# Products of a triangular inverse: the second head's results moved to the other column half of the TensorE array

**Trace summary.** One profiled execution on the slowest core, in us unless ns is written; L12 is line 12 of the kernel. 1 busy time (PEld: TensorE's weight loads), 2 busy tenths in 40 slices (PEclk: granted clock), 3 DMA queues, 4 the chain that ended last, 5 costly groups with the idle time before them and its releaser, 6 DMA issues. The chain is left out here.

```text
span 433.5 us, 15258 instructions; the slowest of 8 cores (431.0 to 433.5 us)
## 1 busy us (share of the span) xinstructions
PE 374.9 (86%) x6598; PEld 280.9 (65%) x6598; DVE 273.1 (63%) x562; ACT 172.3 (40%) x350; POOL 157.4 (36%) x227
## 2 busy tenths in 40 slices
PE   2769889899799799799799899999998979999785
PEld 2346768778668668668668668764845665656554
DVE  4347776895786786786786786534469323594234
ACT  3434234135135135244244212222324781546923
POOL 1429565794193193193293295001002000021020
PEclk9788999999999999999999999959999988999999
DMA  7893000000000000000000000000001010010100
GB/s 181 234 272 105 5 3 3 2 3 5 2 3 5 3 4 3 2 3 3 3 3 4 2 3 3 5 2 0 2 0 26 0 26 2 0 27 0 27 2 18
DMA packets 8726, 10.76 MB, mean 25 GB/s; under 512 B 1194, under 2 KB 6740, under 8 KB 8660
## 3 DMA queue, kind: packets, MB, share of 16 engines
q1 hardware_dynamic: 8660, 9.79, 8.5%
HBM read 8.53 MB, written 0.20 MB: 20 GB/s over the span
## 5 line engine op out<-in xcount | busy, mean ns | idle before, releaser
L844 ACT ACTIVATE b_ysb<-b_wk 128x512 f32<-128x512 f32 x40 | 23.9, 599 | 65.7 <-PE b_wk L466 65.7
L466 PE MATMUL b_wk<-b_td,b_em 64*64 64x64 f32 x1280 | 46.7, 221 | 2.3 <-DVE b_em L1015 2.0
L466 PEld LDWEIGHTS b_wk<-b_td,b_em 64*64 64x64 f32 x1280 | 41.6, 135 | 5.5 <-DVE b_em L1015 4.3
L1287 POOL TENSOR_TENSOR b_mt<-b_mt,b_em 128x192 f32<-128x192 f32 x48 | 39.6, 824 | 14.0 <-DVE b_em L1015 13.9
L451 PE MATMUL b_lv<-b_kq,b_kr 64*64 64x64 f32 x1536 | 36.6, 227 | 3.8 <-issue 1.9
L1015 DVE TENSOR_TENSOR b_em<-b_lv,w_masks 128x512 f32<-128x512 f32 x48 | 32.7, 680 | 11.0 <-PE b_lv L451 10.6
L483 PE MATMUL b_wk<-b_ysb,b_tT 64*64 64x64 f32 x1024 | 38.2, 221 | 0.2 <-ACT b_ysb L844 0.2
L1301 POOL TENSOR_TENSOR b_kr<-b_kr,b_tot 128x256 f32<-128x256 f32 x40 | 26.9, 674 | 29.9 <-PE b_lv L451 29.9
L2049 POOL TENSOR_TENSOR d_qx<-d_qx,d_qc 128x512 f32<-128x512 f32 x6 | 7.6, 1269 | 83.0 <-DVE d_qx L1920 83.0
L840 ACT ACTIVATE b_us<-b_cu 64x128 f32<-64x128 f32 x56 | 15.2, 271 | 51.9 <-PE b_cu L409 51.6
L451 PEld LDWEIGHTS b_lv<-b_kq,b_kr 64*64 64x64 f32 x1536 | 30.0, 136 | 8.7 <-DVE b_kq L1030 4.9
(11 more groups left out here) (294 smaller groups left out, 875.2 us busy)
## 6 DMA issues: line engine op xcount, KB each, us to landing
w_wqkv<-in_wqkv_dram SPq DMA_DIRECT2D x2, 768.0 KB
d_vs<-d_vs SPq DMA_DIRECT2D x8, 130.0 KB, 2.3
w_ff<-in_ff_w_dram SPq DMA_DIRECT2D x3, 256.0 KB, 4.1
w_w<-in_w_dram SPq DMA_DIRECT2D x2, 341.0 KB
w_wv<-in_v_w_dram SPq DMA_DIRECT2D x1, 512.0 KB, 7.1
w_wo<-in_out_w_dram SPq DMA_DIRECT2D x1, 512.0 KB, 10.9
w_awo<-in_wo_dram SPq DMA_DIRECT2D x2, 256.0 KB
w_wqka<-in_k_w_dram SPq DMA_DIRECT2D x1, 448.0 KB, 6.7
```

Source lines behind the costliest of these rows:

```text
L466: mm = nc.tensor.matmul(wk[r, h, cols(c)], em[r, e_slot(l, h), cols(c)], td[b % 2][r, h, cols(c)], start=True, stop=True)
L844: nc.scalar.activation(ysb[:, :, :], wk[:, :, 0:TC], ACT.Copy).then_inc(y_copy.sem, 1)
L1287: nc.gpsimd.tensor_tensor(v, v, halves(em, (e_slot(l, 0) + 1) * TC + Q, n, True, TC - Q, [2 * TC, 2]), ALU.add).then_inc(mt_up.sem, 1)
```

**Timings so far.**

| what | value |
|---|---|
| time, median of 3 runs (lowest to highest) | 437.0 us (435.01 to 438.76) |
| the profiled execution's own time | 435.25 us |
| its span on the slowest core (fastest core) | 433.5 us (431.0 us) |
| TensorE matmul busy | 374.9 us (86%), 6598 instructions |
| VectorE busy | 273.1 us (63%), 562 instructions |
| ScalarE busy | 172.3 us (40%), 350 instructions |
| GpSimd busy | 157.4 us (36%), 227 instructions |
| mean granted TensorE clock, dies 0 and 1 | 0.979, 0.971 |

**Reference program.**

```python
def step(s, inp):
    qt, kt, vt, at, bt = inp
    s = s * at[..., None]
    u = jnp.einsum('bhd,bhdv->bhv', kt, s)
    s = s + bt[..., None, None] * (kt[..., None] * (vt - u)[..., None, :])
    out = jnp.einsum('bhdv,bhd->bhv', s, qt)
    return (s, out)
s_final, outs = jax.lax.scan(step, s0, (tm(q), tm(k), tm(v), tm(alpha), tm(beta)))
```

**Change tried.** For the second head (`h = 1`) the results of both products go to the other half of the columns, and so to the other 64 partitions of PSUM: `out_rows(h, q)` is `block_rows(q)` for the first head and `block_rows(1 - q)` for the second. The operands stay where they are. The results of the second head must come back to the partitions of their token block, and an instruction that moves partitions does so for one half at a time: the one copy of 128x512 becomes one of 128x256 for the first head and two of 64x256 for the second, and the one subtraction of 128x256 becomes one of 128x128 and two of 64x128. The semaphores of both count three for each level, and who waits for them waits for the third.

```diff
--- before.py
+++ after.py
@@ -105,10 +105,10 @@
 DELTA_SIGNALS = dict(
     tensor=dict(q_mm=1, k_mm=1, a_mm=1, v_mm=1, ssq_mm=1, bb_mm=1, lvl_mm=LEVELS, y_mm=LEVELS - 1, z_mm=LEVELS - 1,
                 kh_mm=1, x_mm=NS - 1, u_mm=NS, o_mm=NS - FIRST, su_mm=NS - 1, yT_mm=1, out_mm=1),
-    scalar=dict(q_read=2, k_read=2, alpha_done=1, norm_sqrt=1, u_copy=NS, y_copy=LEVELS - 1, kh_copy=1, rms_sqrt=1,
+    scalar=dict(q_read=2, k_read=2, alpha_done=1, norm_sqrt=1, u_copy=NS, y_copy=3 * (LEVELS - 1), kh_copy=1, rms_sqrt=1,
                 yT_copy=1),
     vector=dict(tT_start=1, tT_up=LEVELS - 2, norm_steps=4, bv_done=1, kab_done=1, kq_start=2, lvl_done=LEVELS,
-                kq_up=LEVELS, t_start=1, t_up=LEVELS - 1, x_done=NS - 1, o_done=2, s_done=NS - 1, y_sum=1,
+                kq_up=LEVELS, t_start=1, t_up=3 * (LEVELS - 1), x_done=NS - 1, o_done=2, s_done=NS - 1, y_sum=1,
                 y_recip=1, acc_done=1),
     gpsimd=dict(qk_done=1, diag_done=1, kr_up=LEVELS, tot_up=LEVELS, mt_up=LEVELS, y_sq=1, y_norm=1))
 
@@ -351,6 +351,10 @@
         def rows(h):
             return slice(h * DK, (h + 1) * DK)
 
+        def out_rows(h, q):
+
+            return block_rows(q ^ h)
+
         def e_slot(l, h):
             return 4 * l + 2 * h
 
@@ -459,17 +463,17 @@
                 if l == 1:
                     pe.wait_ge(t_start.sem, t_start.at(0, b))
                 else:
-                    pe.wait_ge(t_up.sem, t_up.at(0, b, l - 1))
+                    pe.wait_ge(t_up.sem, t_up.at(0, b, 3 * (l - 1)))
                 for c in range(NC):
                     for h, q in ((0, 0), (1, 1), (1, 0), (0, 1)):
                         r = block_rows(q)
-                        mm = nc.tensor.matmul(wk[r, h, cols(c)], em[r, e_slot(l, h), cols(c)], td[b % 2][r, h, cols(c)],
+                        mm = nc.tensor.matmul(wk[out_rows(h, q), h, cols(c)], em[r, e_slot(l, h), cols(c)], td[b % 2][r, h, cols(c)],
                                               start=True, stop=True)
                 mm.then_inc(y_mm.sem, 1)
 
             def t_times(b, l):
 
-                pe.wait_ge(y_copy.sem, y_copy.at(0, b, l))
+                pe.wait_ge(y_copy.sem, y_copy.at(0, b, 3 * l))
                 if l == 1:
                     pe.wait_ge(tT_start.sem, tT_start.at(0, b))
                 else:
@@ -480,7 +484,7 @@
                         y, t = ysb[r, h, cols(c)], tT[b % 2][r, h, cols(c)]
                         if l == LEVELS - 1:
                             y, t = t, y
-                        mm = nc.tensor.matmul(wk[r, h, cols(c)], t, y, start=True, stop=True)
+                        mm = nc.tensor.matmul(wk[out_rows(h, q), h, cols(c)], t, y, start=True, stop=True)
                 mm.then_inc(z_mm.sem, 1)
 
             def turn_k(b):
@@ -841,7 +845,9 @@
 
             def copy_y(b, l):
                 act.wait_ge(y_mm.sem, y_mm.at(0, b, l))
-                nc.scalar.activation(ysb[:, :, :], wk[:, :, 0:TC], ACT.Copy).then_inc(y_copy.sem, 1)
+                nc.scalar.activation(ysb[:, 0, :], wk[:, 0, 0:TC], ACT.Copy).then_inc(y_copy.sem, 1)
+                for q in range(2):
+                    nc.scalar.activation(ysb[block_rows(q), 1, :], wk[out_rows(1, q), 1, 0:TC], ACT.Copy).then_inc(y_copy.sem, 1)
 
             def rms(b):
                 act.wait_ge(y_sum.sem, y_sum.at(0, b))
@@ -1041,7 +1047,7 @@
                                     tT[b % 2][:, :, :].rearrange("p h n -> p (h n)")).then_inc(t_start.sem, 1)
 
             def turn_t(b, l):
-                dve.wait_ge(t_up.sem, t_up.at(0, b, l))
+                dve.wait_ge(t_up.sem, t_up.at(0, b, 3 * l))
                 nc.vector.transpose(tT[b % 2][:, :, :].rearrange("p h n -> p (h n)"),
                                     td[b % 2][:, :, :].rearrange("p h n -> p (h n)")).then_inc(tT_up.sem, 1)
 
@@ -1053,8 +1059,12 @@
                     dve.wait_ge(tT_up.sem, tT_up.at(0, b))
                 elif l == 1:
                     dve.wait_ge(t_start.sem, t_start.at(0, b))
-                v = halves((tT if last else td)[b % 2], 0, n, last, TC, [TC, 2])
-                nc.vector.tensor_tensor(v, v, halves(wk, 0, n, last, TC, [512, 2]), ALU.subtract).then_inc(t_up.sem, 1)
+                own = (tT if last else td)[b % 2]
+                v = halves(own, 0, n, last, TC)
+                nc.vector.tensor_tensor(v, v, halves(wk, 0, n, last, TC), ALU.subtract).then_inc(t_up.sem, 1)
+                for q in range(2):
+                    v = halves(own, TC, n, last, TC, None, Q, q * Q)
+                    nc.vector.tensor_tensor(v, v, halves(wk, 512, n, last, TC, None, Q, (1 - q) * Q), ALU.subtract).then_inc(t_up.sem, 1)
 
             def sum_y(b):
                 dve.wait_ge(y_sq.sem, y_sq.at(0, b))
```

**After the run.** The kernel now needs 5.4% more time.

The changed kernel takes 461.69 us in the median of four runs (460.64 to 462.43), the kernel before 437.32 us beside it: a ratio of 1.054, 95% interval 1.050 to 1.059. It is 24 us slower. The profiled execution took 460.64 us, its slowest core 458.9 us.

A forecast was written before the change was run, and what follows sets the result against it. No engine alone was the limit: of 168 us in the loop TensorE is busy 149, VectorE 127, handing work over in program order. Gains and losses nearly cancel; eight steps of 0 to 0.15 us add about 1 us: 438 us, 431 to 445.

The forecast's parts named there:

- the calls: Inverse's two products per level: 0.69 instead of 1.15 us a call, 0.46 less in each of 80, 37 us of TensorE.
- gains and losses at full clock: Each level of the inverse gains 0.92 and loses 0.97 us on the path; net 0 to 0.15 us a step.
- what is hidden: Where TensorE's other work lies between, the copy is hidden; 0.46 us of second product stands against 0.43 of subtraction.
- The longer copy: ScalarE's three copies take 1.14 us, 0.54 more a level; delays the sigmoid and chain's copy some 0.15 us a step.
- The longer subtractions: VectorE's three subtractions take 0.85 instead of 0.42 us a level; its 11.8 us wait shrinks about as much as they grow.
- The step that failed: Unstated in the loop's sum: prices such as 0.69 us a call and 37 us of TensorE removed hold after the change.
- The rival that was named: VectorE takes longer subtractions undiminished in two of five levels: 7 us, 444 us; chance 0.32 for any slower end.

**Why the prediction was wrong.**

The main cause, shown: TensorE's granted clock falls in the loop. The kernel was forecast at 438 us, within 431 to 445, and took 461.7 us. In six steps of the loop the granted clock went from 1.00 to between 0.77 and 0.85 on the slowest core, and the six steps from 191.4 to 217.5 us. When two unread products were put into TensorE's gaps in a step, with all of the change kept, the clock came back to 1.00 in 23 of the 48 steps that are the last six of the eight cores, the 19 of these that are among the last five steps took 32.6 to 32.9 us as against 32.1 to 32.3 us before, and the kernel took 446.8 instead of 461.7 us. More TensorE work made it 15 us faster.

- **Right: the calls.** The two calls of 16 products at each level of the inverse were to fall from 1.15 to 0.69 us, and did, where the clock is full. Their worth was less than the 4.6 us a step that ten calls of 0.46 us make: with the products moved but copies and subtractions left as before, the step is 1.9 us shorter, and TensorE's busy time fell from 28.4 to 25.9 us. In the trace before, records of other calls stand among those of the longer calls, which suggests that part of the 0.46 us was already in use.
- **Right in the sum: gains and losses at full clock.** They were to cancel to within 0.15 us a step. With the products moved alone a step takes 30.3 us, with the copies and subtractions split alone 34.1 us, 32.2 us before: -1.9 and +1.9. The prices of the copies (1.14 us for three) and of the subtractions (0.86 us) were right too. That the two come out so close is partly luck, as the next point shows, and no run has both parts at full clock without unread products; with them a step takes 32.6 us.
- **Partly wrong: what is hidden.** The longer copy was to cost at most 0.15 us a step. With the copies alone split it cost 0.6 us. The longer subtractions were to be paid by shorter waits of VectorE; with both split and the products left in their columns, VectorE's busy time grew by 1.9 us a step and the step by 1.9 us, of which 1.3 us are the subtractions' by difference. The gain of the move covers it in the sum.
- **The step that failed** is one that the prediction did not even write down: it added durations read at a granted clock of 1.00 in the loop of before, as if the change left the clock alone. It put the price of a lower clock at nothing, and that price is the larger part of the 26.1 us by which the six steps grew: 15.4 us (slowest core) to 20.9 us (core 7) of them came back with the unread products in the gaps. By its own sum it took 37 us of TensorE work out of a loop whose length stayed the same (measured, with the products moved alone, 2.5 us of busy time a step). That is more standing still of an engine whose granted clock can fall to half: in the trace of before it is 0.50 from 33 to 35 us, ahead of the loop's full steps, and after the change a call of a level, which the change does not touch, took 1.14 us at 0.50 instead of 0.69 us at 1.00.
- **The rival that was named** for a slower end was 7 us of longer subtractions on VectorE, 444 us. That path is real (with copies and subtractions split alone the kernel took 451.7 us, 15.6 us more than before), but the moved products pay for it at full clock. The way to 461 us was not among the rivals.

How the two parts work together is a reading of the rows, not a test: moving the products takes TensorE work away, but alone it makes the steps shorter as well (25.9 us of matmul in 30.3). Splitting the copies and subtractions alone leaves the work and lengthens the steps (29.0 us in 34.05). Together the work goes and the steps stay as long. Only then did the clock fall for good; the mean over the cores was 0.96 with the products moved alone, 0.98 with the copies and subtractions split alone, 0.89 with both.

The trace shows the fall. Windows of one and the same stretch of a step, around TensorE's wait for the values that VectorE scales (`b_bv`) and over the 5 us behind it, first before:

```profile
141.00:145.00 4.00, 2.49 (x48) 2.12 (x46) 3.54 (x8) 0.27 (x1) 1.82 (x2) 1.00 0.01 4
145.00:150.00 5.00, 4.57 (x92) 3.42 (x90) 3.96 (x10) 1.37 (x3) 0.00 (x0) 1.00 0.00 0
```

and after:

```profile
84.00:88.00 4.00, 2.07 (x46) 1.56 (x45) 3.88 (x10) 0.55 (x2) 3.14 (x8) 1.00 0.01 2
88.00:93.00 5.00, 4.61 (x91) 4.05 (x92) 4.02 (x7) 1.42 (x4) 3.71 (x12) 0.64 0.01 3
```

Before, TensorE worked 2.49 of 4 us and the clock stayed at 1.00. After, with nearly the same records (48 and 46), it worked 2.07 of 4 us, and the clock was 0.64 over the next 5 us: part of them at 1.2 GHz instead of 2.4. The clock had fallen once before in the same step, behind a stretch that was fuller than either:

```profile
74.00:79.00 5.00, 3.80 (x124) 3.45 (x125) 3.12 (x8) 2.73 (x8) 1.96 (x3) 1.00 0.01 3
79.00:84.00 5.00, 5.00 (x125) 4.70 (x124) 3.60 (x10) 2.38 (x7) 1.63 (x3) 0.66 0.03 7
```

So the busy time of one such stretch does not tell where the clock falls, and which property of TensorE's work it answers to is not shown here. While it is low, TensorE's work takes longer, as the level's call of 1.14 instead of 0.69 us, and the others wait for it: VectorE is busy for 26.4 us in the step of 37.0 us at clock 0.77, and for 26.5 us in one of 32.6 us at clock 1.00 (with the unread products in the gaps).

The Trainium skill, page "TensorE: Matmul & The Clock Gate", section "What's actually happening", says that the low clock is the default and that "activity releases the throttle". This case's traces agree: the clock was 1.00 in the loop of before, 0.80 in the same loop with shorter calls and longer waits, and came back, in 23 of 48 steps in full, when TensorE was given some 2 us of unread work a step.

The Trainium skill, page "TensorEngine Tiling (Array Packing)", section "PSUM Bottleneck", says that tiling speeds up TensorE but not the way out of PSUM, and that after a speedup of four the copies may become the limit. This case agrees in part: the 1.9 us a step that four quarters gain at full clock are as much as the split copies and subtractions cost by themselves, but those cost more because they bring the results back by halves. With copies and subtractions left as they were, the gain of 1.9 us stayed.

What stays open: the remaining 10 us of the kernel with the unread products in the gaps over the kernel before. On its core 7 the first step still had a clock of 0.87 (0.94 before, on the slowest core) and took 3.3 us more, and 25 of the 48 later steps of all cores stood at 0.84 to 0.95. A run with the clock at 1.00 throughout was not made.

**What to carry to other kernels.**

Where a change takes work from TensorE but the step keeps its length, ask what becomes of the granted clock before adding up durations: a row of 1.00 belongs to the kernel that it was read from. Cutting an instruction into halves of the partitions does not halve its time (64x256 took 379 ns, 128x256 took 384 ns), so bringing results back by halves can eat what a faster product gains; look for a layout that needs no way back. The prices of two parts of a change need not add up, so run them together and apart: here +15.6 and -10.1 us made +24.4 us.

**What was not expected of the hardware.**

- The clock fell behind waits that are short one by one. In the stretch from 84 to 88 us after, at a clock of 1.00 and just before the fall, the timeline's longest wait of TensorE is this one, 1.26 us for the scaled values (0.99 us before the change):

```profile
87.95 0.63 PE L550 MATMUL b_pj<-ident,b_bk 128*128 128x128 f32 x4 [1.26 <-DVE b_bv L1108]
```

One wait of that length is not enough: with the unread products in the gaps, this wait fell to 0.27 us, but another of 1.26 us, for a copy of ScalarE, stands in a step whose clock stayed at 1.00.

```profile
107.16 0.33 PE L425 MATMUL b_cu<-b_us,b_kh 64*64 64x64 f32 x4 [1.26 <-ACT b_us L847]
...
119.19 0.63 PE L550 MATMUL b_pj<-ident,b_bk 128*128 128x128 f32 x4 [0.27 <-DVE b_bv L1111]
```

- Unread products can pay: some 2 us a step of them, in the gaps, made the kernel 15 us faster. The same engine given other unread products at other waits, seven a step of 0.59 to 0.70 us each, showed a higher clock as well, but a step at full clock grew to 33.5 us and the kernel gained nothing.
